# Another order of steps on the five engine queues of an eight-core graph-network kernel

**Trace summary.** The page is one execution under the profiler, slowest core; times in us unless marked ns, Lnnn a source line. Parts: engine busy times, 40 slices in busy tenths (PEclk is TensorE's granted clock), DMA queues, the critical chain, the costliest instruction groups (busy, mean ns, idle before and its releaser), DMA issues.

```text
span 221.8 us, 5308 instructions; the slowest of 8 cores (220.2 to 221.8 us)
## 1 busy us (share of the span) xinstructions
PE 211.3 (95%) x1638; PEld 205.2 (93%) x1638; DVE 169.7 (77%) x531; ACT 157.7 (71%) x374; POOL 128.3 (58%) x236
## 2 busy tenths in 40 slices
PE   7899999999999999999999999999999999999960
PEld 7799979999998999999999999999999999999940
DVE  0455655798597879597888986889979779987884
ACT  2367947889897389795788827888747779877740
POOL 1111565889999759892748458482375335347063
PEclk9999999999999999999999999999999999999997
DMA  5999364101000000000000000000000100201112
GB/s 134 279 252 239 121 146 89 30 3 49 3 0 0 4 1 3 0 0 3 1 0 4 0 0 4 1 3 0 0 3 1 47 4 0 95 6 47 47 47 95
DMA packets 9406, 9.77 MB, mean 44 GB/s; under 512 B 1442, under 2 KB 8100, under 8 KB 9380
## 3 DMA queue, kind: packets, MB, share of 16 engines
q1 hardware_dynamic: 9092, 9.18, 15.2%
q10 hardware_dynamic: 288, 0.27, 0.6%
HBM read 7.35 MB, written 2.10 MB: 43 GB/s over the span
## 4 chain that ended last, share of the span: by engine, by line
PE 89%; POOL 3%; DMA 2%; issue 2%; DVE 1%; ACT 0%; POOLq 0%
PE bank L587 20%; PE bank L589 20%; PE bank L588 20%; PE bank L602 6%; PE bank L749 3%; PE bank L650 3%; PE bank L595 3%; PE bank L818 3%; PE bank L824 3%; DMA adjT<-in_adjT 2%; PE bank L708 2%; PE bank L767 1%; PE bank L625 1%; PE bank L801 1%; PE bank L734 1%
## 5 line engine op out<-in xcount | busy, mean ns | idle before, releaser
L884 ACT ACTIVATE x<-x,ln_shift,ln_rstd 128x256 f32<-128x256 f32 x48 | 26.1, 595 | 4.2 <-POOL ln_shift L1429 4.2
L1425 POOL TENSOR_TENSOR ln_rstd<-ln_var_eps,neg_half 128x2 f32<-128x2 f32 x31 | 23.7, 764 | 2.6
L1422 POOL TENSOR_SCALAR ln_var_eps<-ln_mean_var 128x2 f32<-128x2 f32 x31 | 7.9, 256 | 22.9 <-DVE ln_mean_var L1097 21.6
L956 ACT ACTIVATE h_act<-bank,hyp_b_col 128x256 f32<-128x256 f32 x32 | 13.3, 469 | 9.4 <-PE bank L589 5.8
L587 PE MATMUL bank<-w_hop_hi,x3T_hi 128*128 128x256 f32 x64 | 19.1, 299 | 0.0
L587 PE MATMUL bank<-w2c_hi,hT_hi 128*128 128x258 f32 x64 | 19.1, 298 | 0.0
L587 PE MATMUL bank<-kxT_hi,hyp_w1T_hi 128*128 128x256 f32 x64 | 18.6, 290 | 0.0
L588 PE MATMUL bank<-w2c_lo,hT_hi 128*128 128x258 f32 x64 | 18.2, 284 | 0.0
L589 PE MATMUL bank<-w2c_hi,hT_lo 128*128 128x258 f32 x64 | 18.1, 283 | 0.0
L589 PE MATMUL bank<-w_hop_hi,x3T_lo 128*128 128x256 f32 x64 | 18.0, 281 | 0.0
L588 PE MATMUL bank<-w_hop_lo,x3T_hi 128*128 128x256 f32 x64 | 18.0, 281 | 0.0
(11 more groups left out here) (191 smaller groups left out, 860.4 us busy)
## 6 DMA issues: line engine op xcount, KB each, us to landing
x_in<-in_x SPq DMA_DIRECT2D x8, 256.0 KB, 5.0
out<-y SPq DMA_DIRECT2D x7, 256.0 KB, 2.2
adjT<-in_adjT SPq DMA_DIRECT2D x8, 128.0 KB, 6.2
qkv<-in_w_hop SPq DMA_DIRECT2D x2, 384.0 KB, 8.6
x<-in_w SPq DMA_DIRECT2D x2, 256.0 KB, 6.8
h_act<-in_hyp_w1T SPq DMA_DIRECT2D x1, 512.0 KB, 7.9
y_pair<-in_hyp_w2T SPq DMA_DIRECT2D x1, 512.0 KB, 9.0
w_qkv_raw<-in_w_qkv SPq DMA_DIRECT2D x1, 384.0 KB, 9.5
```

What stands on the lines that cost most here:

```text
L884: nc.scalar.activation(buf[p][:, g, :], buf[p][:, g, :], ACT.Identity, bias=shift[n][p][:, g:g + 1], scale=rstd[n][p][:, g:g + 1]).then_in ...
L956: last = nc.scalar.activation(h_act[p][:, h, :], bank_of(f"widen{half}", p)[:, i * G * N:(i + 1) * G * N], ACT.Relu, bias=hyp_b1_col[:, h: ...
L1422: gp.tensor_scalar(var_eps[n][p][:], mean_var[n][p][:, :, 1], EPS, None, ALU.add).then_inc(averaged[n].sem, 1)
L1425: gp.tensor_tensor(rstd[n][p][:], var_eps[n][p][:], neg_half[:], ALU.pow).then_inc(rooted[n].sem, 1)
```

**Starting point.**

| what | number |
| --- | --- |
| time, median of three runs | 223.35 us (222.92 to 223.37) |
| span of the profiled execution, slowest core | 221.8 us (cores 220.2 to 221.8) |
| PE busy | 211.3 us, 95% of the span |
| DVE, ACT, POOL busy | 169.7, 157.7, 128.3 us |
| share of PE in the chain that ended last | 89% |
| granted clock of TensorE, mean of a core | 0.987 to 0.994 |
| PE busy in 12 to 30 us of the span | 17.94 of 18.00 us |
| PE busy in 90 to 200 us of the span | 110.00 of 110.00 us |
| x_in load, issue to landing, median | 5.0 us (the first is issued at 1.21 us) |
| last PE work begins; last DVE instruction ends | 214.09 us; 219.53 us |

**Task.**

```python
def gcn(x, adj, W, b):                       # layer 0 applies this three times, with relu between
    return adj @ (x @ W) + b

def hypergraph_conv(x, adj, W, b):           # layer 1 applies this twice, relu and layer norm between
    H = (adj != 0); w = adj[0]
    Be = 1 / H.sum(over nodes); Dn = 1 / (H @ w)
    return Dn * (H @ (Be * (H.T @ (x @ W.T)))) + b

def attention(x, adj, W_qk, W_v):            # layer 2
    q, k = split(x @ W_qk.T); v = x @ W_v.T
    w = softmax(sum((q @ k.T) * scale * adj, -1), over nodes)
    return w * v

def diffusion(X, A, Wv, bv, aw, ab, Wk, bk): # layer 3, with K = 3
    alpha = A * exp(leaky_relu(sj + si + ab))          # sj, si from X @ Wv + bv and aw
    T = alpha / (alpha.sum(-1) + 1e-12)
    H = 0
    for k in range(3):
        H = H + X @ Wk[k] + bk[k]
        X = T @ X
    return relu(H)

x = layernorm(x + gcn_layers(x, adj)); x = layernorm(x + hypergraph(x, adj))
x = layernorm(x + attention(x, adj));  x = layernorm(x + diffusion(x, adj))
```

**Modification.** Only the numbers in the five tables are others, and with them the order of steps on each queue; no step is added, dropped or altered. The banks follow PE's order, so most steps take another bank. At the head of PE's queue all three filling steps now stand ahead of the first `ax` product, `ax` stands ahead of `k`, and nothing stands between these two and `h1`. ACT issues the load of vec_cols ahead of that of w1, and SP the second x load ahead of the second adj load. In the middle the interleaving of the pairs differs at most places. At the tail PE's last eight steps (from the first s_y2 of the last pair) keep their order: s_y2, s_y2, hop2 of pair 6, s_row, y0, y1, hop1, hop2. On DVE the moments of pair 6 move from between the sums and their reciprocal to behind hop1 of the last pair.

```diff
 PE_PLAN = {
-    "setup_fill0": 4.50,
-    "setup_fill1": 5.70,
-    "setup_fill2": 5.80,
-    "k": (5.50, 12.42, 22.15, 33.98, 70.96, 82.17, 102.65, 108.98),
-    "ax": (5.60, 12.85, 13.72, 17.61, 35.12, 38.26, 48.30, 56.52),
-    "h1": (11.01, 15.99, 19.34, 26.47, 39.12, 43.71, 55.11, 69.56),
+    "setup_fill0": 3.89,
+    "setup_fill1": 0.60,
+    "setup_fill2": 1.26,
+    "k": (7.97, 11.12, 17.07, 26.89, 64.65, 79.47, 93.02, 107.38),
+    "ax": (7.09, 10.24, 11.52, 15.31, 32.12, 37.71, 40.92, 53.22),
+    "h1": (8.79, 13.86, 17.47, 24.18, 35.37, 44.72, 55.59, 68.27),
...
-    "s_row": (131.93, 152.24, 165.44, 175.84, 185.64, 193.88, 197.99, 205.46),
-    "y1": (135.47, 152.90, 156.06, 176.06, 187.48, 190.46, 198.20, 207.08),
-    "hop1": (136.87, 157.90, 171.17, 180.94, 189.59, 197.12, 201.45, 208.49),
-    "hop2": (146.64, 160.82, 174.97, 183.91, 192.57, 202.31, 204.59, 210.61),
+    "s_row": (134.85, 146.76, 160.85, 175.44, 185.53, 192.34, 197.75, 205.17),
+    "y1": (135.45, 155.22, 164.39, 178.23, 180.87, 195.48, 200.59, 206.82),
+    "hop1": (140.76, 153.33, 165.85, 180.06, 188.25, 196.93, 202.05, 208.28),
+    "hop2": (146.95, 160.03, 173.54, 183.26, 190.96, 199.39, 204.35, 210.32),
 }
 ACT_PLAN = {
-    "setup_load_w1": 0.01,
-    "setup_load_vec_cols": 0.02,
-    "setup_w1": 4.31,
+    "setup_load_w1": 1.22,
+    "setup_load_vec_cols": 0.73,
+    "setup_w1": 5.20,
...
 DVE_PLAN = {
...
-    "sums": (137.63, 158.53, 171.81, 181.57, 190.75, 197.75, 202.89, 209.18),
-    "sums_inv": (140.36, 159.17, 172.45, 182.69, 191.39, 198.93, 203.17, 209.80),
-    "hop1": (142.16, 159.58, 172.66, 182.89, 191.60, 199.17, 203.64, 210.00),
+    "sums": (143.81, 155.96, 167.16, 180.69, 189.08, 197.57, 202.78, 208.91),
+    "sums_inv": (145.20, 156.23, 167.97, 182.23, 189.70, 198.38, 203.28, 209.51),
+    "hop1": (145.39, 157.56, 168.61, 182.42, 190.10, 198.62, 203.47, 209.70),
...
-    "moments_ln3": (164.46, 176.00, 184.09, 190.91, 199.01, 207.67, 209.64, None),
+    "moments_ln3": (166.99, 173.73, 185.20, 191.34, 198.45, 206.95, 210.49, None),
...
 SP_PLAN = {
-    "load_adj": (1.20, 2.20, 4.70, 5.70, 6.30, 7.31, 8.32, 10.33),
-    "load": (1.70, 3.20, 4.20, 6.80, 26.61, 27.95, 29.29, 49.01),
+    "load_adj": (0.73, 2.20, 3.18, 5.63, 19.44, 19.93, 20.91, 21.89),
+    "load": (1.22, 1.71, 3.67, 4.16, 16.99, 23.85, 33.81, 44.46),
```

More of the change, by code:

```diff
@@ L34 @@
 PE_PLAN = {
[7 rows of a table removed]
[L42 to L47, removed]
[4 rows of a table removed]
-    "turn_q": (62.47, 72.81, 87.27, 101.02, 111.05, 125.85, 140.24, 160.17),
[7 rows of a table removed]
-    "score": (106.60, 109.41, 137.74, 145.99, 161.69, 174.32, 178.88, 187.26),
[4 rows of a table removed]
@@ L65 @@
-    "s_row": (131.93, 152.24, 165.44, 175.84, 185.64, 193.88, 197.99, 205.46),
[3 rows of a table removed]
[7 rows of a table added]
+    "deg": (25.64, 33.00, 49.24, 73.62, 84.07, 101.98, 115.84, 131.82),
+    "as2": (16.19, 21.85, 31.24, 38.59, 48.36, 66.51, 75.27, 92.15),
+    "s3": (20.38, 29.78, 39.47, 50.31, 62.37, 76.15, 95.50, 118.80),
+    "gcn": (27.29, 33.19, 46.18, 57.05, 71.21, 84.26, 103.63, 126.71),
+    "setup_w2_sums": 28.01,
+    "setup_wa": 25.83,
[4 rows of a table added]
+    "turn_q": (59.27, 71.94, 87.93, 99.94, 109.19, 124.69, 141.57, 159.28),
[7 rows of a table added]
+    "score": (108.61, 112.74, 132.76, 141.76, 159.46, 172.61, 182.33, 192.15),
[4 rows of a table added]
@@ L69 @@
+    "s_row": (134.85, 146.76, 160.85, 175.44, 185.53, 192.34, 197.75, 205.17),
[3 rows of a table added]
 }
 ACT_PLAN = {
-    "setup_load_w1": 0.01,
-    "setup_load_vec_cols": 0.02,
-    "setup_w1": 4.31,
[L74 to L87, removed]
[7 rows of a table removed]
-    "setup_w_qkv": 65.28,
[4 rows of a table removed]
-    "setup_w_s": 102.25,
-    "exp": (109.49, 113.01, 140.02, 148.56, 164.25, 175.21, 181.35, 189.59),
[4 rows of a table removed]
@@ L106 @@
-    "edge": (131.77, 153.76, 166.72, 177.68, 186.19, 194.58, 197.84, 205.25),
-    "y1": (139.53, 156.00, 159.26, 180.85, 189.09, 193.09, 202.15, 208.69),
-    "norm3": (171.21, 184.63, 187.62, 196.01, 202.64, 209.69, 211.66, None),
+    "setup_load_w1": 1.22,
+    "setup_load_vec_cols": 0.73,
+    "setup_w1": 5.20,
+    "ax_hi": (7.73, 12.07, 15.66, 21.60, 33.20, 38.79, 46.84, 58.78),
+    "setup_w2": 9.62,
+    "k": (8.76, 12.57, 24.89, 31.93, 67.18, 80.57, 98.68, 110.51),
+    "h1": (10.15, 16.15, 19.19, 26.13, 37.09, 48.63, 57.31, 69.98),
@@ new lines @@
+    "setup_w3": 15.12,
+    "s2": (14.05, 21.11, 24.40, 35.57, 45.82, 59.28, 71.45, 84.23),
+    "h2": (17.62, 22.93, 33.70, 42.81, 53.52, 71.95, 76.42, 95.90),
+    "adjT_hi": (8.45, 11.77, 41.45, 44.78, 48.32, 75.38, 90.40, 104.62),
+    "s3": (22.10, 31.44, 44.28, 51.96, 64.68, 78.33, 97.68, 120.46),
+    "setup_hyp_w1T": 25.18,
+    "setup_w2_rows": 29.97,
+    "norm0": (32.22, 47.34, 63.70, 73.42, 87.07, 99.27, 115.38, 137.47),
+    "setup_hops": 39.78,
+    "kx_hi": (39.29, 50.83, 68.73, 83.20, 98.18, 107.59, 120.95, 141.47),
[7 rows of a table added]
@@ L109 @@
+    "setup_w_qkv": 68.00,
[4 rows of a table added]
+    "setup_w_s": 90.71,
+    "exp": (109.46, 113.59, 134.22, 146.01, 160.74, 174.02, 183.90, 193.01),
[4 rows of a table added]
+    "edge": (135.81, 148.47, 162.29, 176.02, 184.95, 194.06, 199.24, 205.03),
+    "y1": (139.44, 156.87, 167.75, 179.88, 183.12, 197.13, 202.24, 208.47),
+    "norm3": (171.54, 181.15, 187.81, 195.72, 202.73, 209.10, 212.41, None),
 }
 DVE_PLAN = {
-    "setup_w1": 4.98,
-    "incidence": (4.88, 10.51, 15.65, 16.00, 30.30, 41.29, 77.68, 99.91),
-    "edge_inv": (4.93, 10.56, 16.28, 22.77, 39.01, 52.77, 84.24, 100.31),
@@ L114 @@
[L114 to L122, removed]
@@ L123 @@
-    "setup_vectors": 22.12,
[4 rows of a table removed]
[L128 to L135, removed]
@@ L136 @@
-    "q_red": (64.39, 73.72, 87.69, 102.68, 112.88, 126.27, 140.66, 160.59),
[6 rows of a table removed]
-    "scored": (100.39, 108.76, 133.98, 143.91, 158.10, 173.44, 177.57, 185.94),
-    "max": (107.77, 112.55, 138.19, 147.42, 163.79, 174.75, 179.30, 188.29),
-    "prob_inv": (110.58, 117.67, 141.20, 150.51, 165.33, 177.09, 183.68, 190.67),
-    "setup_w_s_lo": 110.66,
-    "prob": (111.79, 125.84, 141.57, 150.92, 166.19, 178.00, 185.86, 191.14),
[5 rows of a table removed]
-    "sums": (137.63, 158.53, 171.81, 181.57, 190.75, 197.75, 202.89, 209.18),
@@ L154 @@
-    "sums_inv": (140.36, 159.17, 172.45, 182.69, 191.39, 198.93, 203.17, 209.80),
[12 rows of a table removed]
+    "setup_w1": 7.05,
+    "incidence": (5.83, 8.93, 13.31, 14.13, 35.92, 51.53, 74.24, 89.48),
+    "edge_inv": (6.51, 9.61, 14.70, 14.85, 38.37, 58.57, 76.02, 105.05),
+    "ax_lo": (8.15, 12.70, 16.29, 22.24, 33.84, 41.31, 47.48, 60.91),
+    "setup_w2": 10.29,
+    "h1_lo": (11.10, 17.76, 21.25, 30.28, 40.70, 50.23, 63.04, 74.81),
+    "deg_floor": (9.69, 14.78, 25.32, 50.84, 76.09, 93.46, 102.23, 111.61),
+    "deg_rec": (21.86, 22.85, 29.01, 56.33, 80.80, 97.28, 111.46, 116.79),
@@ new lines @@
+    "degree": (23.54, 28.94, 41.92, 62.57, 80.99, 100.89, 113.55, 118.21),
+    "setup_w3": 16.90,
+    "h2_lo": (19.17, 26.00, 35.31, 48.68, 60.30, 73.55, 79.57, 100.96),
+    "kscale": (29.95, 38.04, 56.00, 76.57, 85.71, 103.50, 116.46, 133.49),
+    "setup_vectors": 22.92,
[4 rows of a table added]
+    "setup_w_s": 28.81,
+    "setup_w2c": 36.48,
+    "kx_lo": (39.92, 55.39, 70.16, 83.83, 98.81, 108.22, 121.70, 143.13),
+    "hT_lo0": (50.92, 65.92, 80.18, 93.54, 104.44, 117.60, 129.13, 150.44),
+    "hT_lo1": (52.10, 66.72, 84.44, 94.15, 105.59, 119.97, 134.16, 152.72),
@@ new lines @@
+    "q_add": (53.65, 69.03, 86.04, 95.54, 106.99, 122.31, 136.99, 156.31),
+    "neg_m0": (56.41, 72.89, 88.13, 100.03, 111.53, 123.44, 143.74, 163.43),
+    "neg_m1": (60.22, 74.16, 90.71, 100.13, 113.47, 125.64, 145.12, 164.59),
+    "q_red": (59.67, 72.35, 88.34, 100.34, 110.00, 125.09, 141.97, 160.20),
[6 rows of a table added]
+    "scored": (103.83, 111.76, 129.74, 139.58, 158.75, 171.30, 178.84, 190.90),
+    "max": (109.01, 113.14, 133.16, 143.97, 159.86, 173.40, 183.21, 192.55),
+    "prob_inv": (111.38, 116.39, 136.66, 151.05, 163.84, 175.08, 185.37, 194.01),
@@ L167 @@
+    "setup_w_s_lo": 119.24,
+    "prob": (111.69, 116.87, 136.92, 153.33, 165.00, 176.78, 185.63, 194.26),
[5 rows of a table added]
+    "sums": (143.81, 155.96, 167.16, 180.69, 189.08, 197.57, 202.78, 208.91),
+    "sums_inv": (145.20, 156.23, 167.97, 182.23, 189.70, 198.38, 203.28, 209.51),
[12 rows of a table added]
 }
 POOL_PLAN = {
-    "inc_w": (6.23, 9.06, 16.52, 30.90, 39.26, 72.75, 84.49, 105.27),
-    "weight": (7.04, 9.88, 17.34, 17.60, 46.80, 66.82, 81.91, 107.77),
-    "adjT_lo": (24.40, 30.09, 40.07, 43.23, 57.98, 58.80, 93.84, 96.00),
@@ L172 @@
-    "x_b3": (25.22, 26.57, 27.91, 47.63, 52.30, 71.41, 94.66, 120.74),
-    "root0": (35.05, 40.89, 53.65, 59.62, 82.17, 86.98, 108.03, 128.71),
-    "setup_hyp_w1T": 36.72,
```

(60 more changed lines are left out.)

**Estimate beforehand.** The prediction took PE to bound the kernel, so only start, stream waits and tail could shrink: 0.7 + 0.1 + 0.1 = 0.9 us from 223.35, giving 222.4 us, range 220.6 to 224.0.

**Effect.** Run time went up by 4.9%.

The changed kernel takes 234.52 us (median), the kernel before 223.36 us on the same chip: a ratio of 1.049 (95% interval 1.0457 to 1.0523), 4.9% slower. The prediction was 222.4 us.

What follows compares the result with a forecast made beforehand.

Steps and rivals of the forecast that it cites:

- a start 0.7 us earlier: At PE's start, filling leaves the gap, ax goes first, its splits run during k; h1 near 9.9 us, some 0.7 us earlier.
- a stream of steps with 0.1 us less waiting: In PE's stream between h1 and the last hop2, the 0.4 us wait can go, others can come; gain of 0.1 us.
- a tail 0.1 us shorter: At the tail, DVE's 0.25 us for pair 6's moments leaves the way between sums and hop1, partly overlapped; gain of 0.1.
- strongest way to a slower time: At the start, filling stays at 0.25 us a record until 10.0 us; kernel takes 224.2 us; slower overall 0.22.
- The smaller one: In the stream, a new wait of a microsecond in any moved step cancels the gain; slower overall 0.22.

**Why the prediction was wrong.**

The prediction had three terms: a start 0.7 us earlier, a stream of steps with 0.1 us less waiting, and a tail 0.1 us shorter, 0.9 us together. The second is the step that failed: in place of a gain of 0.1 us, PE's stream of steps lost 12.56 us on the slowest core.

**The main cause.** The same work in the new order makes PE wait for operands that come late. We read this from the starts of PE's steps: the time from each step's first matmul to the next step's, less the least that such a step takes in either kernel, is its excess. On the slowest core the excess grew by 12.56 us: 6.12 us between h1 of the first pair and 45 us, and 6.44 us behind 45 us. A start 1.27 us earlier took a small part back, and the last hop2 began 11.27 us later (214.09 to 225.36 us). Half of the loss behind 45 us, and a part of that ahead of it, is DVE work that takes longer while POOL works beside it; ahead of 45 us late loads and a lower clock of TensorE add to it.

**Behind 45 us** the loss was 6.4 us on each of the eight cores. Half of it, 3.3 us, goes away when POOL's two additions of xx (they make x2 of x1 and a bias row) for pairs 4 to 7 are cut from 512 elements a partition to 4, which leaves out that part of the work. While POOL ran one of them, a DVE operation on four elements a partition took 1.24 us and ended within 0.02 us of POOL's; with the additions cut it took 0.15 us. The order on DVE was the same in both runs, so POOL's work, and not DVE's order alone, made PE's waits of 1.65 us (for a split of DVE's, hT_lo) and 0.94 us (for DVE's scores). In the kernel before, the same cut changed nothing (ratio 0.999, 0.997 to 1.0008). The additions slow DVE there too (a split of 128x512 elements took 1.35 us beside one of them, and 0.69 us with them cut), but not where PE is about to need DVE's result. Cutting them also makes POOL's queue shorter, and that part was not taken apart; the durations on DVE show the blocking directly.

Which DVE operations are hit can be read in the trace of the changed kernel near 92 us, DVE first:

```profile
92.37 0.69 DVE L1105 TENSOR_TENSOR kxT_lo<-bank,kxT_hi 128x512 fp32r<-128x512 f32 x1
...
92.98 0.96 DVE L1105 TENSOR_TENSOR hT_lo<-h_act,hT_hi 128x512 fp32r<-128x512 f32 x1
```

```profile
92.11 1.29 POOL L1452 TENSOR_TENSOR x<-x 128x512 f32<-128x512 f32 x1
```

kxT_lo has one input in PSUM (a bank) and keeps its 0.69 us beside POOL's addition. hT_lo has both in SBUF and ends 0.54 us after POOL's addition (93.94 against 93.40 us); alone it takes 0.67 us. The Trainium skill, page "SBUF — State Buffer", section "Who interferes with whom", says that a VectorE instruction with two SBUF inputs contends with a GpSimd instruction that reads SBUF, and that the pair of ports they share is held for a whole instruction and not divided. The trace agrees: 1.24 us for a split that takes 0.15 us alone, over when POOL's addition is.

Of the remaining 3.1 us behind 45 us, three steps that stood a place or two too far back on POOL and DVE account for 1.7 to 1.8 us: with them ahead, and the additions cut, the excess was 11.4 us, against 9.9 us before. Of the 1.5 us that were left, 0.7 us were a new wait that came in with these moves; the rest stays open. Moving late steps without freeing DVE did little: seven moves took away four waits of 0.64 to 1.65 us, and 1.3 us was won, because waits of 1.68 and 0.70 us came in at later steps.

**Ahead of 45 us** the loss is the meeting of three orders, those of SP, POOL and DVE, and no single one is the cause. On the slowest core of the changed kernel three parts make up 5.7 us of excess: 2.4 us of waiting for a load, 1.5 us of waiting for a split of DVE's (h1T_lo), and 1.8 us in steps that ran at a low clock.

The load: SP's queue stood still from 8.2 to 18.6 us behind an x load that waits for a buffer. The small load of dif_ab, on whose semaphore PE's step wa waits too, was issued at 22.62 us and landed 8.2 us later, and wa began at 31.01 us. With the x load put back behind the weights, the weights came in time, but PE waited up to 2.9 us for the fourth pair's inputs, the wait for h1T_lo stayed, and the time fell by only 0.4%.

The split: POOL's additions of the bias rows (x_b3) stand beside DVE's splits in the new order. DVE first, in the changed kernel, then POOL:

```profile
18.52 1.26 DVE L1053 TENSOR_TENSOR w_lo<-x,w_hi 128x512 fp32r<-128x512 f32 x1
19.70 1.78 DVE L1105 TENSOR_TENSOR h1T_lo<-h1T_raw,h1T_hi 128x512 fp32r<-128x512 f32 x1
```

```profile
19.18 1.76 POOL L1398 TENSOR_TENSOR x<-x_in,b_b_rows 128x512 f32<-128x512 f32 x1
```

Both splits have two inputs in SBUF, and the median h1T_lo of this trace takes 0.68 us. So the blocking that costs 3.3 us behind 45 us is at work here too; with the old loads, where these additions come later, PE did not wait at that step on any core.

With all loads in the old order, three cores lost almost nothing. On three others POOL waited for the bias rows, which the new order asks for early, and made inc_w (an operand of PE's step k) of pair 3 late, for which PE waited 3.5 to 3.9 us; on the last two, small DVE operations beside POOL's additions were late. With the additions of the bias rows moved behind inc_w as well, seven of eight cores of the traced execution came within 1.6 us of the old excess. On the eighth, three DVE operations of one or two elements took 1.28, 1.21 and 2.31 us beside POOL's work, against 0.15 to 0.16 us on another core, and PE waited 3.1 us for what DVE made behind them. Which core is hit depends on when the additions begin against DVE's work: POOL starts them when the rows land, between 19.8 and 25.0 us in this execution, and on two cores where they began late DVE was through with those three before. With the xx additions cut and three steps moved as well, one of four executions came to 224.87 us, against 223.75 us before the change; in the three others one or two cores were still late.

A wait of PE costs more than its length here. In the changed kernel, after a wait of 2.2 us, the granted clock was 0.55 from 33.5 to 37 us, and the step there took 3.40 us against 1.89 us before. On the eighth core just named it was 0.51 from 32 to 38 us, and three of the steps that followed without a further wait took 3.0 us more than their least.

**The start** was right on the traced core only. All eighteen filling records took 2.21 us (5.52 to 7.73 us), 0.12 us each, so ax began at 7.73 us and h1 at 9.37 instead of 10.64 us, 1.27 us earlier and not 0.7. The prediction had the filling end between 8.0 and 10.0 us; its own lower figure of 0.13 us a record gives 7.9 us. But core 5 was the latest of the eight in the kernel before: the median start of h1 over the cores was 9.39 us before and 9.62 us after. The gain was read from an outlier.

**The tail** was over-sized. Taking DVE's 0.25 us of moments from between the sums and their reciprocal shortened the way from the last hop1 to the last hop2 by 0.02 us, not 0.1: the operation had overlapped.

**The rivals.** The prediction's strongest way to a slower time, the filling kept at half speed, did not happen. The smaller one, a new wait in the stream, was priced at one microsecond; it was the right mechanism and should have been the main one. A stream with a single wait of 0.4 us in 200 us shows how well the old order fits these durations. It says nothing of the new order, and most places of four queues had changed.

**What to carry to other kernels.**

When a change reorders several in-order queues at once, a saturated engine's trace shows how little can be won (here a single wait of 0.4 us in the stream), and the loss is open: give the waits of the new order a price by how many steps moved, not by the one wait that the old order shows. Look at which VectorE operations with two SBUF inputs will now stand beside long GpSimd operations just before TensorE needs their result; in the old order of this kernel the same additions cost nothing (ratio 0.999). On all-core programs read a start time from all cores, because the slowest core of one execution can be slow for a reason that does not repeat.

**What the runs showed that was not expected.**

- A GpSimd addition of 128x512 elements made a VectorE operation on four elements last 1.24 us instead of 0.15 us. Similarly two operations on two elements took 1.21 and 1.27 us, and a tensor_scalar on two elements, with a single SBUF input, took 2.36 us beside a GpSimd operation on 128x1024 elements (2.39 us).
- The loss behind 45 us was the same on all eight cores within 0.1 us (16.29 to 16.39 us of excess), while that ahead of 45 us, where the loads are, ran from 2.8 to 7.6 us.
- After PE's wait of 2.2 us on the slowest core the eight matmul records of w2_sums took 3.40 us, against 1.89 us before, while the granted clock (33.5 to 37 us) was 0.55.
